# Six token buffers, a later residual load, earlier activation tables, later lower halves and a 20-turn loop in an image tower with routed experts

## The chip, the cores and the metric

One core of a Trainium2 chip runs the whole program as one launch. The metric is the device time of an execution in microseconds (us); three executions of the kernel before were timed, and one more was taken with the profiler. A difference of about 0.2% is the smallest that such runs can tell from no change.

## The reference

The input is 64 images of 96x96x3 in float32. The tower has three parts, and each residual is kept:

```python
h = patchify(x, 16) @ W_proj.T + b_proj + pos_emb          # 64 images x 36 patches, 256 wide
h = h + attn(layernorm(h))                                 # one block: delta rule, then an inner layer
h = h + ffn(layernorm(h))                                  # two rounds of routed experts

def attn(x):
    n = layernorm(x, w1, b1)
    q, k = l2norm(silu(n @ Wq)), l2norm(silu(n @ Wk))      # 8 heads of 128
    v, beta, alpha = silu(n @ Wv), sigmoid(n @ Wb), sigmoid(n @ Wa)
    S_t = a_t (I - b_t k_t k_t^T) S_{t-1} + b_t k_t v_t^T  # per head, over 36 tokens
    x = x + (S_t^T q_t for all heads) @ Wo
    return x + gelu(layernorm(x, w2, b2) @ W1 + b1) @ W2 + b2

def ffn(z):
    for _ in range(2):                                     # LOOPS
        zn = rmsnorm(z, w)
        the two best of 8 experts by softmax(zn @ router_w), weights made to sum to 1
        z = z + sum over the two: weight * (silu(zn @ w1[e]) * (zn @ w3[e])) @ w2[e]
    return z
```

There are 2304 tokens, so each round sends 4608 rows of 256 numbers through an expert with an inner width of 512.

## The kernel before

The program is written by hand for each engine: TensorE (PE) multiplies, VectorE (DVE), ScalarE (ACT) and GpSimd (POOL) do the rest, SyncE (SP) starts most transfers. Each engine runs its own list in the order in which the code issues it, and engines wait for one another through counting semaphores. Nothing is scheduled by a tool: the order of the work is the order of the lines. To keep float32 accuracy every operand of a product is held as two float16 halves, a high one (ACT, a rounded copy) and a low one (DVE or POOL, the rest), and each product is three matmuls (high by high, low by high, high by low).

`phase_tokens` projects the patches. `phase_attend` runs over eight units of eight images (UNITS). It makes the queries, keys and their products first, and DVE solves the triangular systems of the delta rule in four batches. Then, unit by unit, PE mixes the values (L545), projects them (`out_project`), turns the rows over (L565) and runs the inner layer in eight chunks (`feed_up` at L585, `feed_down` at L597). Around it DVE takes the residual (`residual`, L1007), normalizes (`second_norm`, L1015), makes the low halves of the heads (`heads`, L989) and of the inner chunks (`feed`, L1026). ACT makes the high halves: `heads` (L709), `values` (silu at L699, copy at L703), `feed` (gelu at L728, copy at L731). POOL makes the low halves of the values (L832) and the roots (`rstd`, L817). Silu and gelu need different tables in ACT, which an instruction ACT_TABLE_LOAD brings.

Units 5, 6 and 7 also split the first 18 of 24 pieces of expert weights (`E_UNITS = {5: (0, 5, 6), 6: (6, 11, 13), 7: (13, 18, 18)}`): ACT the high half (`expert_hi`, L764 and L766), DVE the low half (`expert_lo`, L1062 and L1065). SP stores both halves to memory (`expert_out`, L1184 and L1185) and loads the next raw piece into the buffer (`expert_in`, L1180). There are five raw buffers (EB), so piece t+5 is loaded once the low half of piece t is made. Of a unit's three numbers the first two bound the pieces whose low halves DVE makes ahead of `residual`; those from the second to the third come later in the unit. SP's list after pieces of unit u also holds `load_unit(u + 2)` (eight loads, L1145) and `store_rows` (L1164, L1165).

`phase_moe` does two rounds. A round sums squares, scales every row (`normed` on ACT) into a stage buffer and stores it to a table `zn_d` in memory (`rows_out`, six stores of 384 KB); there are two stage buffers, the first halves of the two `wide` tiles. Meanwhile DVE and PE work out which token stands in which place (`slots`, `route`; the last of it is L1697), with spins on PE in between, matmuls whose results nobody uses (L1392). Then POOL gathers the rows of 43 tiles of 128 places, each of one expert (L1358), once all six stores have landed and the places are known; PE runs the 43 turns: turn the rows over (L1451), up (two times twelve matmuls, L1461), turn over (L1471), down (twelve matmuls, L1481); POOL scatters the results (L1368). SP then loads them back (L1339) and DVE adds the pairs (`combine`). In round 0 SP also loads the residual `h` (L1333, six loads of 384 KB), which the second round needs.

On PE 40 of the 43 turns are a hardware loop (L1511) of four turns a pass; the last three are written out. The loop of turns, and the wait that a stage buffer has:

```python
with nc.tensor.Fori(0, (Q - 3) // 4) as i:          # L1511
    e = expert(i * 4)
    for r in range(4):
        e = turn(i * 4 + r, r % 2, e, (r + 2) % 4, i + (r + 2) // 4, True, True)
...
b = u % 2                                            # normed(r, u), L1549
if u >= 2:
    act.wait_ge(zn_stored[b], 16 * (u // 2) + since(r)(zn_stored[b]))
```

Of the kernel before, what the change touches and what calls it, by code (L numbers as in the profile page):

```python
# [6 lines left out]
ACT = mybir.ActivationFunctionType  # L7
# [9 lines left out]
D = 256  # L17
# [369 lines left out]
def phase_attend(nc, m):  # L387
# [13 lines left out]
    with ExitStack() as own:  # L401
# [39 lines left out]
        at_h, at_l = (g[:].rearrange("p a b c -> p (a b c)").bitcast(F16).rearrange("p (f t) -> p f t", t=UT) for g in gsb)  # L441
        ht_h, ht_l = (w[0][:, 0:KD * UT].rearrange("p (k t) -> p k t", t=UT) for w in (m.qk_hi, m.qk_lo))
        x2, n_tok = m.pos, m.bproj[:].rearrange("p (j d) -> p j d", d=D)
        out_ps, fed_ps = (m.ps[0:TT, b:b + 2, :].rearrange("p b n -> p (b n)")[:, 0:TPU * D] for b in (6, 4))
        nt_ps = m.ps[:, 6:8, 0:UT]
        FC = F // 128
# [205 lines left out]
        def _(act):  # L652
# [116 lines left out]
            for u in range(UNITS):  # L769
                if u in E_UNITS:  # L770
                    for t in range(E_UNITS[u][0], E_UNITS[u][2]):
                        expert_hi(t)
                if u + 1 < UNITS:
                    heads(u + 1)
                if u == 0:
                    values(2, 0, VH // 2)
                rows_over(u)
                if u + 2 < UNITS:
                    values(u + 2, VH // 2 if u == 0 else 0, VH)
                feed(u)  # L780
# [82 lines left out]
        def _(dve):  # L863
# [210 lines left out]
            for u in range(UNITS):  # L1074
                late = at_b == LATE and u >= 2
                if u in E_UNITS:
                    for t in range(E_UNITS[u][0], E_UNITS[u][1]):
                        expert_lo(t)
                residual(u)
                if u == 0:  # L1080
                    heads(1)
                second_norm(u)
                if u in E_UNITS:
                    for t in range(E_UNITS[u][1], E_UNITS[u][2]):
                        expert_lo(t)
                if 1 <= u < UNITS - 1:
                    heads(u + 1)
                if u + 2 >= UNITS:
                    rows_over(u)
                if u >= 1:  # L1090
                    rows_done(u - 1)
                if u + 2 < UNITS:
                    rows_over(u)
                if u >= 1:
                    last_norm(u - 1)
                if late or u == 0:
                    at_b, at_k = solve(at_b, at_k, 4.5)
                feed(u)
                if u == 0:
                    at_b, at_k = solve(at_b, at_k, 13.0)  # L1100
                    assert at_b == LATE
                elif at_b == LATE:
                    at_b, at_k = solve(at_b, at_k, 6.5 if u < SOLVE_UNITS else 13.0)
                assert u < SOLVE_UNITS or at_b > LATE
# [114 lines left out]
def phase_moe(nc, m):  # L1219
# [3 lines left out]
    with ExitStack() as own:  # L1223
# [9 lines left out]
        ss, ssv, rms = sb("ss", [128, RT], F32), sb("ssv", [128, RT], F32), sb("rms", [128, RT], F32)  # L1233

        wide = [sb(f"wide{i}", [128, TPU * 2 * D], F32) for i in range(2)]
        stage = [w[:, 0:TPU * D].rearrange("p (j d) -> p j d", d=D) for w in wide]
        scratch = [sb(f"scratch{i}", [128, D], F32) for i in range(3)]
        zt = [sb(f"zt{i}", [128, KD, RU_ROWS], F32) for i in range(2)]
        logit, ex = sb("logit", [128, RT, E], F32), sb("ex", [128, RT, E], F32)
# [31 lines left out]
        si = [cut(4 * D + p * FE, FE) for p in range(2)]  # L1271
        g = [cut(4 * D + 2 * FE + p * FE, FE) for p in range(2)]
        assert 4 * D + 4 * FE <= 3 * PIECE
        BACKS = 4
        EARLY_WIDE = 4
        assert LATE_PIECES == RU and EARLY_PIECES >= 2 * E
# [33 lines left out]
        def _(sp):  # L1310
# [17 lines left out]
            for r in range(LOOPS):  # L1328
                stood = since(r)
                if r == 0:  # L1330
                    sp.wait_ge(m.h_stored, 16 * UNITS)
                    for w in range(RU):
                        sp.dma_start(spread(m.wide_h[:, w, :]), m.wide_rows(m.h_d)[w]).then_inc(h_loaded, 16)  # L1333
                for p in range(2):
# [54 lines left out]
        def _(pe):  # L1389
# [34 lines left out]
            def slots(r):  # L1424
# [5 lines left out]
                for n, (c, t0) in enumerate(STEPS):  # L1430
# [3 lines left out]
                                                start=(n == 0 and t == 0), stop=(n == len(STEPS) - 1 and t == TC - 1))  # L1434
                    last.then_inc(spread_used, 1)
                    spin(XT, 1)
                spin(XT, 8)

            def loop(r):
                stood = since(r)  # L1440

                def expert(q):
                    return nc.tensor.value_load(table[0:1, bass.ds(q, 1)], min_val=0, max_val=E - 1)
# [44 lines left out]
                if r == 0:  # L1488
                    pe.wait_ge(w_loaded, 16 * 4)
                    pe.wait_ge(w_lo, ONE + LATE_PIECES)  # L1490
                for q in range(2):
                    rows_over(q, q, 0)
                e0 = expert(0)
# [13 lines left out]
                    return e_next  # L1507


                assert (Q - 3) % 4 == 0  # L1510
                with nc.tensor.Fori(0, (Q - 3) // 4) as i:  # L1511
                    e = expert(i * 4)
                    for r in range(4):
                        e = turn(i * 4 + r, r % 2, e, (r + 2) % 4, i + (r + 2) // 4, True, True)
                e = turn(Q - 3, 0, expert(Q - 3), 2, (Q - 3) // 4, True, True)
                e = turn(Q - 2, 1, e, 0, 0, False, True)
                turn(Q - 1, 0, e, 0, 0, False, False)
# [11 lines left out]
        def _(act):  # L1529
# [17 lines left out]
                last.then_inc(sq_act, 1)  # L1547

            def normed(r, u):  # L1549
                b = u % 2  # L1550
                if u >= 2:
                    act.wait_ge(zn_stored[b], 16 * (u // 2) + since(r)(zn_stored[b]))
                for j in range(TPU):
                    last = nc.scalar.activation(stage[b][:, j, :], m.wide_n[:, u, j * D:(j + 1) * D], ACT.Copy, scale=rms[:, u * TPU + j:u * TPU + j + 1])
                last.then_inc(zn_ready, 1)

            def rows_out(r, u):
                act.wait_ge(zn_ready, u + 1 + since(r)(zn_ready))
                act.dma_start(zn_rows[u], stage[u % 2]).then_inc(zn_stored[u % 2], 16)

            def loop(r):
                stood = since(r)
# [353 lines left out]
```

## Time and profile before

| | |
|---|---|
| median of 3 runs | 1182.36 us (1182.18 to 1184.72) |
| the profiled execution | 1183.68 us, its span 1181.9 us |
| busy share: PE, DVE, ACT, POOL | 84%, 60%, 48%, 39% |
| chain that ended last: PE, DMA, DVE | 36%, 4%, 3% |
| its largest lines | PE L1461 19%, PE L1481 9%, PE L1471 3%, DMA zn_d 2% |
| PE instructions recorded | 8366 |

The profile is of one execution. Busy shares are means over very unlike stages: up to about 623 us the attention units, then the experts, in which a stretch before each loop of turns leaves PE idle. The chain of waits is followed back from the end, so a stage is on it when nothing could have ended the program sooner there. In the timelines a number in brackets is the idle time of the engine before the row, with what ended it; behind an x stands how many instructions a row stands for. A row with SPq or ACTq is a start of transfers, and its time is that of the starts.

### The profile page before, as it was taken

The page shows a single profiled execution, that of the slowest core. Times are in us where ns is not written, and L with a number is a line of the kernel's source. Part 1 is how long each engine was busy: PE and PEld are TensorE (multiplying, and loading weights), DVE is VectorE, ACT ScalarE, POOL GpSimd, SP SyncE. Part 2 cuts the span into 40 slices and gives each one's busy share as a digit, 9 for nine tenths or more (in the row PEclk, how much of TensorE's full clock was granted, in tenths as well). Part 3 has the DMA queues.
Part 4 walks back from the last instruction along what each step waited for, and adds up shares of the span by engine and source line. Part 5 has one row for each costly group of instructions (what it writes and reads, how often), then busy time and mean ns, then how long its engine had stood idle before and what let it go on. Part 6 is the DMA issues. An engine that isn't in the chain of part 4 may idle for free. (4 is left out here: it accounts for less than half of the span.)

```text
span 1181.9 us, 24583 instructions
## 1 busy us (share of the span) xinstructions
PE 994.4 (84%) x8366; PEld 705.8 (60%) x8367; DVE 711.3 (60%) x1899; ACT 562.8 (48%) x1126; POOL 456.4 (39%) x352
## 2 busy tenths in 40 slices
PE   6979998978878988999887379999996589999990
PEld 5856555544657865887775146666664356666660
DVE  6745569988568686866756434444445744444445
ACT  4549887756464557378635233323323433233320
POOL 5740084652774425332212034434430155344420
PEclk9989999989889998999989579999998689999996
DMA  6403412132101011354558811111114211111116
GB/s 226 138 18 80 133 45 77 43 96 56 51 12 35 10 43 33 124 183 136 214 166 305 315 54 54 58 56 53 58 49 174 85 50 53 58 53 53 58 44 249
DMA packets 87410, 112.32 MB, mean 95 GB/s; under 512 B 48896, under 2 KB 62816, under 8 KB 86304
## 3 DMA queue, kind: packets, MB, share of 16 engines
q1 hardware_dynamic: 71104, 77.40, 20.0%
q0 software_dynamic: 8256, 22.56, 6.1%
q10 hardware_dynamic: 7968, 11.27, 2.8%
q8 instruction: 51, 0.84, 0.3%
q14 instruction: 31, 0.25, 0.1%
HBM read 70.51 MB, written 40.69 MB: 94 GB/s over the span
## 5 line engine op out<-in xcount | busy, mean ns | idle before, releaser
L1368 POOL DMA_INDIRECT y_d<-e_ys,e_target x86 | 84.9, 988 | 223.9 <-DVE e_ys L1744 220.1
L1575 ACT ACTIVATE e_gt_h<-ps 128x512 f16<-128x512 f32 x86 | 51.3, 597 | 226.3 <-PE ps L1471 226.3
L1461 PE MATMUL ps<-experts_hi,e_xt_h 128*128 x344 | 132.1, 384 | 0.7 <-ACT e_xt_h L1566 0.5
L1461 PE MATMUL ps<-experts_hi,e_xt_l 128*128 x344 | 132.0, 384 | 0.0
L1461 PE MATMUL ps<-experts_lo,e_xt_h 128*128 x344 | 131.8, 383 | 0.0
L1732 DVE SCALAR_TENSOR_TENSOR e_raw<-ps,e_raw 128x512 f32<-128x512 f32 x86 | 59.5, 692 | 101.3 <-PE ps L1461 101.3
L1358 POOL DMA_INDIRECT e_raw<-zn_d,e_token x86 | 83.7, 973 | 71.1 <-DMA zn_d<-e_wide 30.6
L1736 DVE TENSOR_TENSOR e_gt_l<-ps,e_gt_h 128x512 f16<-128x512 f32 x86 | 59.5, 692 | 66.4 <-ACT e_gt_h L1575 66.4
L1481 PE MATMUL ps<-experts_hi,e_gt_h 128*128 x344 | 93.8, 273 | 3.1 <-DVE e_gt_l L1736 3.1
L1481 PE MATMUL ps<-experts_hi,e_gt_l 128*128 x344 | 93.8, 273 | 0.0
L1481 PE MATMUL ps<-experts_lo,e_gt_h 128*128 x344 | 93.8, 273 | 0.0
L832 POOL TENSOR_TENSOR wall_lo<-g_qks,wall_hi 108x512 f16<-108x512 f32 (+1 forms) x48 | 67.0, 1403 | 27.2 <-ACT wall_hi L703 24.6
L1570 ACT ACTIVATE e_raw<-ps 128x512 f32<-128x512 f32 x86 | 51.4, 597 | 53.8 <-PE ps L1461 53.8
L479 PE MATMUL ps<-nt_hi,wall_hi 128*128 128x288 f16 x256 | 75.2, 294 | 0.0
L817 POOL TENSOR_TENSOR rstd<-vareps,minus_half 96x3 f32<-96x3 f32 x16 | 15.8, 988 | 153.1 <-DVE vareps L1001 153.0
L479 PE MATMUL ps<-nt_hi,wall_lo 128*128 128x288 f16 x256 | 74.6, 292 | 0.0
L479 PE MATMUL ps<-nt_lo,wall_hi 128*128 128x288 f16 x256 | 74.4, 291 | 0.0
L925 DVE TENSOR_TENSOR g_square<-g_square,g_prod 128x64 f32<-128x64 f32 (+35 forms) x276 | 73.5, 309 | 0.1
L921 DVE TENSOR_TENSOR g_prod<-g_square 128x64 f32<-128x64 f32 (+35 forms) x276 | 72.6, 305 | 0.5
L1744 DVE TENSOR_SCALAR e_ys<-ps 128x256 f32<-128x256 f32 x86 | 36.5, 425 | 55.4 <-PE ps L1481 55.4
L709 ACT ACTIVATE g_ot_h<-ps 128x288 f16<-128x288 f32 x64 | 24.7, 410 | 81.8 <-PE ps L545 81.5
L873 DVE TENSOR_TENSOR qk_lo<-g_qks,qk_hi 128x576 f16<-128x576 f32 x64 | 50.5, 790 | 20.3 <-ACT qk_hi L669 18.1
(262 smaller groups left out, 2866.5 us busy)
## 6 DMA issues: line engine op xcount, KB each, us to landing
t_xin<-x_dram SPq DMA_DIRECT2D x8, 864.0 KB, 4.7
e_wide<-y_d SPq DMA_DIRECT2D x8, 768.0 KB, 5.6
gram_d<-g_gsb SPq DMA_DIRECT2D x128, 40.5 KB
g_gram<-gram_d SPq DMA_DIRECT2D x4, 1296.0 KB, 6.1
g_square<-experts_dram SPq DMA_DIRECT2D x10, 512.0 KB, 6.6
experts_hi<-ehi_d SPq DMA_DIRECT2D x2, 2304.0 KB, 16.0
zn_d<-e_wide ACTq DMA_DIRECT2D x12, 384.0 KB, 2.4
g_w_out<-rest_dram ACTq DMA_DIRECT2D x16, 256.0 KB, 2.8
```

The source lines that it names most:

```text
L479: last = nc.tensor.matmul(m.ps[:, 2 * p + c, 0:UT], a, b, start=(i == 0), stop=(i == len(terms) - 1))
L832: nc.gpsimd.tensor_tensor(v_l[g][0:rows, half * 512:half * 512 + 512], vs[half][0:rows, :], v_h[g][0:rows, half * 512:half * 512 + 512], A ...
L921: link(nc.vector.tensor_tensor(share, wt(b)[:, s, s:SEQ].unsqueeze(1).to_broadcast([128, c1 - c0, n]), at(b)[:, c0:c1, s].unsqueeze(2).to_ ...
L925: ins = nc.vector.tensor_tensor(wt(b)[:, c0:c1, s:SEQ], wt(b)[:, c0:c1, s:SEQ], share, ALU.subtract)
L1358: nc.gpsimd.indirect_dma_start(xs[q % 4][:], None, m.zn_d, bass.IndirectOffsetOnAxis(ap=token[:, q:q + 1], axis=0)).then_inc(gathered[q % ...
L1368: nc.gpsimd.indirect_dma_start(m.y_d, bass.IndirectOffsetOnAxis(ap=target[:, q:q + 1], axis=0), ys[q % 2][:], None).then_inc(scattered[q % ...
L1461: last = nc.tensor.matmul(m.ps[:, 2 * p + c, :], x, w[:, bass.ds(e * (KD * FE) + k * FE, FE)], start=(n == 0), stop=(n == 3 * KD - 1))
L1481: last = nc.tensor.matmul(m.ps[:, Y, 0:D], x, w[:, bass.ds(e * (FE // 128 * D) + f * D, D)], start=(n == 0), stop=(n == 3 * FE // 128 - 1))
L1570: nc.scalar.activation(si[p][:], m.ps[:, 2 * p, :], ACT.Silu, scale=1.0 / WS).then_inc(silu_ready, 1)
L1575: nc.scalar.activation(gt_h[:], m.ps[:, GT, :], ACT.Copy).then_inc(gt_hi, 1)
L1732: nc.vector.scalar_tensor_tensor(g[p][:], m.ps[:, 2 * p + 1, :], 1.0 / WS, si[p][:], ALU.mult, ALU.mult).then_inc(g_ready, 1)
L1736: nc.vector.tensor_tensor(gt_l[:], m.ps[:, GT, :], gt_h[:], ALU.subtract).then_inc(gt_lo, 1)
```

## The change

There are six edits, and all arithmetic stays as it is.

1. ACT runs silu on one column of a constant tile into the new `table_touch` in units 1 to 5, behind the weight pieces and ahead of `heads(u + 1)`.
2. DVE makes the low halves of the pieces from the second to the third bound (piece 5 in unit 5, pieces 11 and 12 in unit 6) behind `feed(u)` and no longer behind `second_norm(u)`. SP's list is the same.
3. `stage` has six buffers (four halves of `wide`, two cuts of `raw`), and `normed` doesn't wait for a store.
4. In round 0 SP's six loads of `h` also wait until PE has turned over the rows of four tiles, so they start in the loop of turns.
5. PE ends `slots` with three spins and not eight; eight spins stand in `loop`, behind the waits for places and weights and ahead of the first rows.
6. The loop on PE holds 20 turns a pass, so a round has two passes and not ten.

```diff
@@ phase_attend, ACT
                     for t in range(E_UNITS[u][0], E_UNITS[u][2]):
                         expert_hi(t)
+                if u >= 1 and u + 2 < UNITS:
+                    nc.scalar.activation(table_touch[:], m.minus_half[:, 0:1], ACT.Silu)
                 if u + 1 < UNITS:
                     heads(u + 1)
@@ phase_attend, DVE
                 second_norm(u)
-                if u in E_UNITS:
-                    for t in range(E_UNITS[u][1], E_UNITS[u][2]):
-                        expert_lo(t)
                 if 1 <= u < UNITS - 1:
                     heads(u + 1)
...
                 feed(u)
+                if u in E_UNITS:
+                    for t in range(E_UNITS[u][1], E_UNITS[u][2]):
+                        expert_lo(t)
@@ phase_moe
-        stage = [w[:, 0:TPU * D].rearrange("p (j d) -> p j d", d=D) for w in wide]
+        stage = [a.rearrange("p (j d) -> p j d", d=D) for a in [w[:, i * TPU * D:(i + 1) * TPU * D] for w in wide for i in range(2)] +
+                 [cut(i * TPU * D, TPU * D) for i in range(2)]]
@@ phase_moe, SP
                     sp.wait_ge(m.h_stored, 16 * UNITS)
+                    sp.wait_ge(xt_ready, 4 + stood(xt_ready))
@@ phase_moe, PE
-                spin(XT, 8)
+                spin(XT, 3)
...
                     pe.wait_ge(w_lo, ONE + LATE_PIECES)
+                spin(XT, 8)
                 for q in range(2):
                     rows_over(q, q, 0)
...
-                with nc.tensor.Fori(0, (Q - 3) // 4) as i:
-                    e = expert(i * 4)
-                    for r in range(4):
-                        e = turn(i * 4 + r, r % 2, e, (r + 2) % 4, i + (r + 2) // 4, True, True)
+                TURNS = 20
+                with nc.tensor.Fori(0, (Q - 3) // TURNS) as i:
+                    e = expert(i * TURNS)
+                    for r in range(TURNS):
+                        e = turn(i * TURNS + r, r % 2, e, (r + 2) % 4, i * (TURNS // 4) + (r + 2) // 4, True, True)
@@ phase_moe, ACT
             def normed(r, u):
-                b = u % 2
-                if u >= 2:
-                    act.wait_ge(zn_stored[b], 16 * (u // 2) + since(r)(zn_stored[b]))
                 for j in range(TPU):
-                    last = nc.scalar.activation(stage[b][:, j, :], m.wide_n[:, u, j * D:(j + 1) * D], ACT.Copy, scale=rms[:, u * TPU + j:u * TPU + j + 1])
+                    last = nc.scalar.activation(stage[u][:, j, :], m.wide_n[:, u, j * D:(j + 1) * D], ACT.Copy, scale=rms[:, u * TPU + j:u * TPU + j + 1])
```

DVE in unit 6, before: behind `second_norm(6)` the low halves of pieces 11 and 12 (their buffers are called wall_lo and nt_hi here, tiles that are free by then), then `heads(7)`, the rows of unit 5 and `feed(6)`.

```order
L1015 SCALAR_TENSOR_TENSOR bproj<-pos,mv,rstd 96x256 x3
L1062 SCALAR_TENSOR_TENSOR wall_lo<-g_gram,norm_ws,wall_hi 128x512 x2
L1062 SCALAR_TENSOR_TENSOR nt_hi<-g_square,norm_ws,nt_hi 128x512 x2
L989 SCALAR_TENSOR_TENSOR g_ot_l<-ps,g_ot_h 128x288 x8
L1021 TENSOR_TENSOR qk_lo<-wp_hi,qk_hi 128x576
L1031 SCALAR_TENSOR_TENSOR h<-ps,h 96x768
```

And the same place now, up to the first pieces of unit 7:

```order
L1018 SCALAR_TENSOR_TENSOR bproj<-pos,mv,rstd 96x256 x3
L992 SCALAR_TENSOR_TENSOR g_ot_l<-ps,g_ot_h 128x288 x8
L1024 TENSOR_TENSOR qk_lo<-wp_hi,qk_hi 128x576
L1034 SCALAR_TENSOR_TENSOR h<-ps,h 96x768
...
L1041 SCALAR_TENSOR_TENSOR n<-h,mv,rstd 96x256 x3
L1029 TENSOR_TENSOR g_gsb<-g_sq,g_gsb 128x288 x8
L1065 SCALAR_TENSOR_TENSOR wall_lo<-g_gram,norm_ws,wall_hi 128x512 x2
L1065 SCALAR_TENSOR_TENSOR nt_hi<-g_square,norm_ws,nt_hi 128x512 x2
L1065 SCALAR_TENSOR_TENSOR nt_lo<-g_square,norm_ws,nt_lo 128x512 x2
```

The two piece rows moved from ahead of the heads to behind the last inner chunk; nothing else on DVE moved but piece 5 in the same way in unit 5.

ACT between two units, before: the end of `feed`, the heads, the rows, and the table load right before the first silu.

```order
L731 ACTIVATE g_gsb<-g_sq 128x288
L709 ACTIVATE g_ot_h<-ps 128x288 x8
L715 ACTIVATE wp_hi<-ps,ln 128x288 x2
L719 ACTIVATE qk_hi<-wp_hi 128x576
L699 ACT_TABLE_LOAD
L699 ACTIVATE g_qks<-ps 108x512
```

And now:

```order
L732 ACTIVATE g_gsb<-g_sq 128x288
L775 ACT_TABLE_LOAD
L775 ACTIVATE g_table_touch<-minus_half 128x1
L710 ACTIVATE g_ot_h<-ps 128x288 x8
L716 ACTIVATE wp_hi<-ps,ln 128x288 x2
L720 ACTIVATE qk_hi<-wp_hi 128x576
L700 ACTIVATE g_qks<-ps 108x512
```

The table load and the one-column silu stand ahead of the heads, in five units. On PE the listing has 6,383 instructions before and 8,033 now: the 16 more turns in each of the two loops.

## Rows read from the trace of the kernel before

**Rows 1.** The chain of waits: start, us, what; the last store of the table, round 0.
```profile
678.77 2.41 DMA zn_d<-e_wide
```
**Rows 2.** DMA queues from 655 to 661 us: packets, MB, share of 16 engines.
```profile
q1 hardware_dynamic: 106, 2.49, 97.5%
q10 hardware_dynamic: 79, 0.08, 3.8%
```
**Rows 3.** DMA from 662 to 668 us: all packets and their sizes.
```profile
DMA packets 2153, 2.16 MB, mean 361 GB/s; under 512 B 93, under 2 KB 2150, under 8 KB 2150
```
**Rows 4.** Timelines of SP, DVE, POOL and PE at the start of round 0.
```profile
648.47 16.04 SPq L1333 DMA_DIRECT2D h<-h_d  x6
...
665.68 0.19 DVE L1697 TENSOR_SCALAR e_token<-e_token 128x43 uint32<-128x43 uint32 x1
...
682.06 1.23 POOL L1358 DMA_INDIRECT e_raw<-zn_d,e_token  x1 [30.55 <-DMA zn_d<-e_wide]
...
685.49 0.66 PE L1451 MATMUL ps<-ident,e_raw 128*128 128x128 f32 x2 [17.65 <-DMA e_raw<-zn_d,e_token]
```
**Rows 5.** The chain in the loop of round 0: the first twelve up matmuls of a turn.
```profile
694.73 2.59 PE ps L1461 x12
...
708.39 2.59 PE ps L1461 x12
...
713.58 2.59 PE ps L1461 x12
...
878.00 2.59 PE ps L1461 x12
```
**Rows 6.** DMA queues: the whole span (q8), then from 714 to 884 us (its only queue).
```profile
q8 instruction: 51, 0.84, 0.3%
...
q0 software_dynamic: 3408, 9.31, 17.5%
```
**Rows 7.** The chain's first up matmuls of round 0, and DVE behind them.
```profile
688.29 4.69 PE ps L1461 x12
...
693.10 0.69 DVE L1732 SCALAR_TENSOR_TENSOR e_raw<-ps,e_raw 128x512 f32<-128x512 f32 x1 [0.77 <-PE ps L1461]
```
**Rows 8.** Timelines of ACT and POOL around the silu tables of units 4 and 5.
```profile
496.23 1.28 ACT L699 ACT_TABLE_LOAD   x1
...
528.26 1.51 ACT L709 ACTIVATE g_ot_h<-ps 128x288 f16<-128x288 f32 x4 [4.54 <-PE ps L545]
...
498.86 7.76 POOL L832 TENSOR_TENSOR wall_lo<-g_qks,wall_hi 108x512 f16<-108x512 f32 x6 [0.62 <-ACT wall_hi L703]
```
**Rows 9.** Timelines of SP and ACT: loads and stores of units 5 and 6.
```profile
531.59 5.64 SPq L1145 DMA_DIRECT2D wbd<-w_d  x8
...
554.19 0.34 SPq L1184 DMA_DIRECT2D ehi_d<-wall_hi  x1
...
559.59 1.33 ACT L764 ACTIVATE wall_hi<-g_gram,norm_ws 128x512 f16<-128x512 f32 x2 [1.97 <-DMA g_gram<-experts_dram]
562.18 1.34 ACT L764 ACTIVATE nt_hi<-g_square,norm_ws 128x512 f16<-128x512 f32 x2 [1.26 <-DMA g_square<-experts_dram]
```
**Rows 10.** Timeline of DVE in units 5 to 7.
```profile
552.75 1.42 DVE L1062 SCALAR_TENSOR_TENSOR wall_lo<-g_gram,norm_ws,wall_hi 128x512 f16<-128x512 f32 x2 [0.77 <-ACT wall_hi L764]
...
568.34 2.10 DVE L989 SCALAR_TENSOR_TENSOR g_ot_l<-ps,g_ot_h 128x288 f16<-128x288 f32 x5
...
586.13 0.46 DVE L1026 TENSOR_TENSOR g_gsb<-g_sq,g_gsb 128x288 f16<-128x288 f32 x1 [0.40 <-ACT g_gsb L731]
...
592.47 1.22 DVE L1065 SCALAR_TENSOR_TENSOR nt_hi<-g_square,nt_hi 128x1024 f16<-128x1024 f32 x1
593.61 0.95 DVE L1007 SCALAR_TENSOR_TENSOR pos<-ps,n 96x768 f32<-96x768 f32 x1
```
**Rows 11.** Waits of PE from 560 to 605 us: in total, times, longest.
```profile
PE ps L545 <- DVE g_ot_l L989: 4.5, 1, 4.5
PE ps L565 <- DVE bproj L1015: 2.4, 1, 2.4
```

More of the change, by code:

```diff
@@ L443, in phase_attend @@
         x2, n_tok = m.pos, m.bproj[:].rearrange("p (j d) -> p j d", d=D)
+        table_touch = sb("table_touch", [128, 1], F32)
         out_ps, fed_ps = (m.ps[0:TT, b:b + 2, :].rearrange("p b n -> p (b n)")[:, 0:TPU * D] for b in (6, 4))
@@ L1273, in phase_moe @@
         assert 4 * D + 4 * FE <= 3 * PIECE
+        stage = [a.rearrange("p (j d) -> p j d", d=D) for a in [w[:, i * TPU * D:(i + 1) * TPU * D] for w in wide for i in range(2)] +
+                 [cut(i * TPU * D, TPU * D) for i in range(2)]]
+        assert len(stage) == RU
         BACKS = 4
@@ L1507, in turn @@
                     return e_next
-                assert (Q - 3) % 4 == 0
-                with nc.tensor.Fori(0, (Q - 3) // 4) as i:
-                    e = expert(i * 4)
-                    for r in range(4):
-                        e = turn(i * 4 + r, r % 2, e, (r + 2) % 4, i + (r + 2) // 4, True, True)
+                TURNS = 20
+                assert (Q - 3) % TURNS == 0 and TURNS % 4 == 0
+                with nc.tensor.Fori(0, (Q - 3) // TURNS) as i:
+                    e = expert(i * TURNS)
+                    for r in range(TURNS):
+                        e = turn(i * TURNS + r, r % 2, e, (r + 2) % 4, i * (TURNS // 4) + (r + 2) // 4, True, True)
                 e = turn(Q - 3, 0, expert(Q - 3), 2, (Q - 3) // 4, True, True)
@@ L1558, in rows_out @@
                 act.wait_ge(zn_ready, u + 1 + since(r)(zn_ready))
-                act.dma_start(zn_rows[u], stage[u % 2]).then_inc(zn_stored[u % 2], 16)
+                act.dma_start(zn_rows[u], stage[u]).then_inc(zn_stored[u % 2], 16)
             def loop(r):
```

## The prediction, made before the changed kernel ran

> **What bounds the kernel now.** I read the page first: PE is busy for 84% of the span, and the lines of the turns of the experts lead the chain of waits. So the question for each edit is whether it stands in a stage where PE works without a pause, or in one where PE waits, and for whom. The chain then shows two such places. In the loop of round 0 it runs from 694.73 to 878.00 us through nothing but PE: the first up matmuls of a turn follow one another [rows 5], and a step in which the loop jumps back is longer (708.39 to 713.58, 5.19 us) than a plain one. Ahead of that loop the chain is made of stores of the token table, the last of which takes 2.41 us [rows 1]. The timelines say the same from the other side: the places are known at 665.87 us, yet POOL's first gather waits until 682.06 for the stores, and PE takes its first rows at 685.49 [rows 4]. The DMA views tell why. From 655 to 661 us the queue of the weights moves 106 packets with 2.49 MB and the queue of the stores 79 packets with 0.08 MB [rows 2]: big and small packets take turns, so the stores crawl. From 662 to 668 us nearly every packet is below 2 KB and the rate is 0.36 MB a microsecond [rows 3]; by then the loads of h, started from 648.47 on [rows 4], share it. Last I read the timelines of units 5 to 7, where DVE and PE wait around the pieces of weights [rows 8 to 11].
>
> The sum is made against the profiled execution, 1183.68 us (span 1181.9); it lies 1.32 above the median of the runs, and that is taken off at the end.
>
> **Stores and buffers (edits 3 and 4).** All six stages are now written without a wait, so up to six stores can stand in the queue, and the h loads no longer share the queues. The six hold 2.36 MB (six of 384 KB). Until 662 us they get no more than before, about 0.08 MB in 6 us [rows 2]. Then 2.28 MB at 0.36 a microsecond [rows 3] are 6.3 us, so the last lands at 668.3. From the last landing (678.77 + 2.41 = 681.18) to PE's first rows it is now 4.31 us [rows 1, 4], and I leave that: 672.6 and not 685.5, a gain of 12.9. What is late next is the places, known at 665.87 with 3.43 us from gather to PE: 669.3, so the gain is at most 16.2. At the least, stores go one by one at 2.41 each as the last one does alone [rows 1]: 14.0 us behind 662 for what is left, 676.0, PE at 680.3, a gain of 5.2. I take the middle value, since the loads of h are of the same size and of the same small packets, and several of them in flight together reach that rate [rows 3]. The h loads themselves now fall into the loop, where the one queue in use takes 17.5% of the engines' time [rows 6]; 2.36 MB more at the rate above are 6.6 us of one stretch, while four gathers stand ahead of PE. I put them at 0, with up to +3 if a scatter or gather is late.
>
> **The loop (edit 6).** Between 694.73 and 878.00 us lie 39 steps of 40 turns, nine of them with a jump back [rows 5]. Nine at 5.19 leave 136.6 us for 30 plain ones, 4.55 each, so a jump costs 0.64. Of nine a round one stays: 16 times 0.64 is 10.2 us less, the second round taken as the first; nothing hides it, as the chain has only PE there. The jump that stays goes back over five times as much code. No code packet came while the four-turn loop ran: all the packets of that stretch are on another queue [rows 6]. A packet of code takes 0.3% of 16 engines' 1181.9 us over 51, which is 1.1 us [rows 6]. I charge one for each of the two jumps, 2.2, which leaves -8.0; the ends are -10.2 (none) and -3.2 (3.5 us each: a packet and a landing of 2.41 [rows 1]). The Trainium skill, "Runtime: NRT & Kernel Launch", section "Instruction fetch mechanics", says that prefetch is sequential and that a taken branch to a target outside the current two pages waits until the page is fetched. The quiet code queue under the short loop agrees with that, and for the long loop it speaks for the dearer end.
>
> **Spins (edit 5).** The up matmuls at the start of round 0 take 4.69 us where the same twelve take 2.59 in the loop [rows 5, 7]. Spins right ahead of the first rows may save that 2.1, but DVE's gating stood only 0.77 us behind PE [rows 7], so -0.5, between 0 and -2.1. The spins themselves lie in PE's wait of 17.65 us for the first gather [rows 4].
>
> **Table loads (edit 1).** A load takes 1.28 us, and ACT waits 4.54 for PE's mix at the place where the touch of unit 5 now stands [rows 8], which hides it. But the values go on to POOL, whose first low half waited for ACT by 0.62 us [rows 8] in unit 4; before that POOL was busy itself, so no more than this can come through there. I take two such waits for the five units, -1.3; the ends are 0 and five full loads, -6.4.
>
> **Late pieces (edit 2).** The edit aims at PE's waits of 4.5 us for DVE's heads, which stand behind pieces 11 and 12, and of 2.4 us for DVE's rows [rows 11]. What is queued behind the moved rows is SP: in its list the store of piece 5 and all that follows. The first low half behind `feed(5)` is now that of piece 5; it needs no wait for ACT and is done at 552.75 - 0.77 + 1.42 = 553.4 us [rows 10]. SP starts its two stores and a load (some 1.2, at 0.34 and a little more each), the eight loads of unit 7 (5.64) and two row stores (some 0.9), and comes to piece 6 at 561.2, which was stored at 554.19 [rows 9]. From that store to the next raw piece on ACT it is 5.4 us, and 2.6 to the one after [rows 9], so pieces 11 and 12 reach ACT at 566.6 and near 568, and no longer at 559.59 and 562.18. ACT's high half of piece 12 (1.34) ends at 569.4, its first head follows (0.4), and DVE's heads start near 569.8 instead of 568.34 [rows 10]: +1.4, so the wait is not removed, only handed from DVE to the load. In unit 7 it is worse. With F for the end of `feed(6)`, 586.59, the residual starts now at F + 7.0 (593.61, [rows 10]). After the change pieces 11 and 12 are done behind F, at +1.4 and +2.7; the loads of pieces 16 and 17 wait for these low halves and reach ACT at F + 6.8 and F + 9.4 by the same 5.4 and 2.6; high and low half of piece 17 take some 1.3 and 1.2 [rows 9, 10], and DVE's residual is behind them at F + 11.9: 4.9 later. PE already waits for that chain [rows 11], so all of it counts. Together +6.3; at best both waits go, -6.8, at worst the pieces land one spacing later still, +8.5.
>
> **Sum.** -12.9 - 8.0 - 0.5 - 1.3 + 6.3 = -16.4: 1167.3 for the profiled execution, 1166.0 on the median.
>
> **Rivals.**
> - The late pieces work as meant: the store of piece 5 costs SP nothing that counts and both waits go. Then -6.8 takes the place of +6.3, which gives 1152.9. The two waits for DVE speak for it; SP's order, in which the unit's loads stand behind that store, speaks against it. Chance 0.10.
> - The dearer jump: each of the two waits for a packet and its landing, 3.5 us, which gives 1170.8. For it: the longer body; against it: no such fetch is seen in any row here. The page of the skill named above would make this the rule. Chance 0.20.
> - The stores gain little: ACT's starts block once a few stores are in flight, as SP's six h starts did, which took 16.04 us [rows 4], and the stores go one by one. The gain is 5.2 instead of 12.9: 1173.7. In that case the buffers don't do what they say, since the queue and not the buffer held ACT. Chance 0.12.
> - Slower: the unrolled code comes in behind PE. 51 packets served 6,383 listed instructions on PE; the new body's 20 turns, about 103 instructions for every two turns by the difference of the listings (1,650 for 32), are 1,032, run twice in each of two rounds: 4,128, or 33 packets. At 1.1 us each and nothing hidden that is +36: 1202. It decides once a packet stalls PE for 0.5 us (16.4 over 33). Against it: PE went through all the straight code of the attention units in the same way, and the page's chain puts only 2% on issue. Chance 0.04.
>
> **Numbers.** The forecast has 0.54. From 1156 to 1172 it takes in the forecast with its unknown ends (most of the table loads, the cheaper jump, +3 for the h loads) and the dearer jump; outside lie most of the first, third and last rival, some 0.2. A change under 0.2% (2.4 us) can hardly be told from none. The gains of the loop and of the stores come from different stages, so that both must fail, or the code must stall, for it not to be faster: faster 0.94, same 0.02, slower 0.04.
>
> **What would show it.** Right, in the profile after: no wait on ACT between the six scalings of round 0, the last store landing some 7 us behind the weights and PE's first rows some 13 us earlier against the end of the attention units; steps of 4.55 us but for one in 20; table loads ahead of the heads; PE's wait in unit 6 with a load or ACT as its releaser, and a longer one in unit 7 behind the residual. Wrong: waits of PE inside the 20 turns with code packets beside them, a gather that still starts over 14 us behind the places, or PE's waits in units 6 and 7 gone.

## The result, and the profile after

The median went from 1182.98 to 1169.59 us; the ratio of the runs is 0.9892, with a 95% interval from 0.9864 to 0.9921. That is 1.1% faster, inside the range and with the sign that was forecast, and 3.6 us above the forecast time of 1166.0. The profiled execution of the changed kernel took 1174.14 us, the longest of its four, so the two profiled executions are only 9.5 us apart where the medians are 13.4 apart; what the unprofiled executions did in those 4 us no trace tells. The smallest step that can be told from none is also larger than the 0.2% taken from three executions: single executions of the kernel before, taken again beside the later runs, lie between 1177.70 and 1188.43 us.

The page of the changed kernel, its span, PE's busy time and the queue of code:

```profile
span 1172.4 us, 24463 instructions
...
PE 991.7 (85%) x8372; PEld 707.6 (60%) x8373; DVE 713.2 (61%) x1899; ACT 563.4 (48%) x1131; POOL 454.8 (39%) x352
...
q8 instruction: 70, 1.15, 0.4%
```

PE is no busier in microseconds; there were 51 packets of code [rows 6] and there are 70. To see where the time went I took the same events in both traces and the stretch from each to the next; the last work is the last addition on DVE:

| stretch in the profiled executions, us | before | after | difference |
|---|---|---|---|
| start to the end of `feed(5)` on DVE | 551.98 | 548.06 | -3.9 |
| from there to the start of `residual(7)` | 41.63 | 52.46 | +10.8 |
| to the first scaling of round 0 | 57.94 | 56.14 | -1.8 |
| to PE's first rows of round 0 | 33.94 | 22.74 | -11.2 |
| to the first down matmul | 11.66 | 11.07 | -0.6 |
| to the last down matmul of round 0 | 197.26 | 192.32 | -4.9 |
| to the first down matmul of round 1 | 62.62 | 62.99 | +0.4 |
| to the last down matmul of round 1 | 198.12 | 199.41 | +1.3 |
| to the end of the last work | 23.99 | 24.41 | +0.4 |

**Start of round 0.** The timelines of DVE, POOL and PE, the rows that answer to [rows 4], and from the chain the start of the last store (667.69) with the time to its landing:

```profile
670.81 0.18 DVE L1702 TENSOR_SCALAR e_token<-e_token 128x43 uint32<-128x43 uint32 x1
...
676.41 1.23 POOL L1364 DMA_INDIRECT e_raw<-zn_d,e_token  x1 [19.78 <-DMA zn_d<-e_raw]
...
679.40 0.69 PE L1457 MATMUL ps<-ident,e_raw 128*128 128x128 f32 x2 [6.38 <-DMA e_raw<-zn_d,e_token]
```

```profile
667.69 7.83 DMA zn_d<-e_raw
```

The gather stood 16.2 us behind the places before (665.87 to 682.06) and stands 5.4 behind them now (670.81 + 0.18 to 676.41). The transfers from 668 to 673 us, just behind the weights, belong to the stores alone:

```profile
DMA packets 1910, 1.90 MB, mean 380 GB/s; under 512 B 79, under 2 KB 1909, under 8 KB 1909
...
q10 hardware_dynamic: 1906, 1.87, 106.1%
```

In the kernel before, the stretch of [rows 3], from 662 to 668 us, belonged mostly to the loads of h (q1), with the stores on q10:

```profile
q1 hardware_dynamic: 1872, 1.89, 90.8%
q10 hardware_dynamic: 280, 0.27, 12.8%
```

**Units 5 to 7.** The waits of PE from 555 to 612 us, which answer to [rows 11]:

```profile
PE ps L546 <- ACT g_ot_h L710: 8.0, 1, 8.0
PE ps L566 <- DVE bproj L1018: 7.9, 1, 7.9
```

4.5 us for DVE became 8.0 for ACT, and 2.4 for DVE's rows became 7.9. Timelines of SP, ACT and DVE show the chain, in the order of the list: SP's store of piece 5, the loads of unit 7, the store of piece 6; ACT's waits for pieces 11, 12, 16 and 17; the low half of piece 11 and the residual of unit 7 on DVE.

```profile
549.41 0.32 SPq L1187 DMA_DIRECT2D ehi_d<-g_w_out  x1
...
550.75 4.09 SPq L1148 DMA_DIRECT2D wbd<-w_d  x8
...
555.83 0.67 SPq L1187 DMA_DIRECT2D ehi_d<-wall_hi  x1
...
563.59 1.33 ACT L765 ACTIVATE wall_hi<-g_gram,norm_ws 128x512 f16<-128x512 f32 x2 [7.86 <-DMA g_gram<-experts_dram]
566.17 1.33 ACT L765 ACTIVATE nt_hi<-g_square,norm_ws 128x512 f16<-128x512 f32 x2 [1.24 <-DMA g_square<-experts_dram]
...
594.69 1.06 ACT L767 ACTIVATE wall_hi<-g_gram 128x1024 f16<-128x1024 f32 x1 [3.58 <-DMA g_gram<-experts_dram]
598.29 1.06 ACT L767 ACTIVATE nt_hi<-g_square 128x1024 f16<-128x1024 f32 x1 [2.54 <-DMA g_square<-experts_dram]
...
587.84 1.41 DVE L1065 SCALAR_TENSOR_TENSOR wall_lo<-g_gram,norm_ws,wall_hi 128x512 f16<-128x512 f32 x2
...
600.52 0.94 DVE L1010 SCALAR_TENSOR_TENSOR pos<-ps,n 96x768 f32<-96x768 f32 x1
```

**The jump back.** Steps are taken here from the first down matmul of a turn to that of the next. In round 0 the step with the jump takes 5.25 us, like those of before [rows 5]; from 783 to 872 us, the second pass, there is no packet of code, and the only queue is

```profile
q0 software_dynamic: 1776, 4.85, 17.5%
```

In round 1 the step takes 12.14. The chain around it (the x12 of L1467 are all the up matmuls of a turn, two times six and not two times twelve):

```profile
1029.90 2.59 PE ps L1467 x12
1032.49 1.31 PE ps L1487 x12
1033.80 5.41 issue
1039.21 1.08 PE ps L1477 x4
1040.29 0.43 PE ps L1457 x2
1040.72 3.92 PE ps L1467 x12
```

PE waits for nothing that a semaphore shows. The queues from 1033 to 1045 us have three packets of code; six more follow from 1045 to 1131 us, so this pass is fetched again to its end, and no later step of it is above 4.56 us until the written-out turns:

```profile
q0 software_dynamic: 144, 0.39, 11.9%
q8 instruction: 3, 0.05, 1.7%
```

And the stretches around the jump, with PE's busy time and the granted clock in the columns behind the length:

```profile
1028.00:1033.50 5.50, 5.50 (x41) 1.00 0.21 60
1033.50:1039.20 5.70, 0.30 (x3) 0.76 0.23 65
1039.20:1043.20 4.00, 3.99 (x13) 0.50 0.00 0
1043.20:1052.00 8.80, 8.80 (x60) 1.00 0.10 32
```

The granted clock is 1.00 (2.4 GHz) until PE falls idle, and PE comes back at 0.50 (1.2 GHz): the up matmuls take 3.92 instead of 2.59 us. So the stall has two parts, 5.4 us of standing and some 2 of slow work.

### The profile page after: what moved, and what is told of

Same layout as the page of the kernel before. It is cut to its first block and busy times, and to the rows that moved or that the text cites. A ratio compares the mean times of both kernels' runs of the same rounds, so it can differ in the third digit from the quotient of the medians.

```text
span 1172.4 us, 24463 instructions
## 1 busy us (share of the span) xinstructions
PE 991.7 (85%) x8372; PEld 707.6 (60%) x8373; DVE 713.2 (61%) x1899; ACT 563.4 (48%) x1131; POOL 454.8 (39%) x352
## 3 DMA queue, kind: packets, MB, share of 16 engines
q8 instruction: 70, 1.15, 0.4%
## 5 line engine op out<-in xcount | busy, mean ns | idle before, releaser
L1467 PE MATMUL ps<-experts_hi,e_xt_h 128*128 x344 | 132.3, 385 | 0.9 <-ACT e_xt_h L1571 0.9
L1467 PE MATMUL ps<-experts_lo,e_xt_h 128*128 x344 | 132.1, 384 | 0.0
L1467 PE MATMUL ps<-experts_hi,e_xt_l 128*128 x344 | 132.0, 384 | 0.0
L666 ACT ACTIVATE g_qks<-ps 128x576 f32<-128x576 f32 x64 | 41.5, 649 | 41.1 <-DVE qk_lo L876 23.0
```

What stands on the lines that cost most here:

```text
L1467: last = nc.tensor.matmul(m.ps[:, 2 * p + c, :], x, w[:, bass.ds(e * (KD * FE) + k * FE, FE)], start=(n == 0), stop=(n == 3 * KD - 1))
```

## The experiments

All twelve start from the changed kernel. "Corrected" means that the start of `residual(0)`, which wanders by several us between profiled executions, is taken off both sides. It doesn't remove everything: up to the end of `feed(5)` the kernels that are alike there still differ by some 2 us (226.7 to 228.6 behind `residual(0)`).

**Edit 2 undone.**

```diff
                 second_norm(u)
+                if u in E_UNITS:
+                    for t in range(E_UNITS[u][1], E_UNITS[u][2]):
+                        expert_lo(t)
...
                 feed(u)
-                if u in E_UNITS:
-                    for t in range(E_UNITS[u][1], E_UNITS[u][2]):
-                        expert_lo(t)
```

> The changed kernel with the late pieces back behind second_norm (edit 2 undone, all else kept). Theory (the late pieces cost, by SP's order in unit 5 and by the loads that wait for the low halves in unit 7): PE's waits of 8.0 us in unit 6 and 7.9 in unit 7 shrink to those of the kernel before, near 4.5 and 2.4, the residual of unit 7 starts some 9 to 10 us sooner than in the changed kernel, and the median is 1169.6 - 9 = 1160 to 1162 us. Rival (the waits have another cause, the earlier tables for instance, which bring PE to the mix of unit 7 sooner and only lengthen the wait): the residual of unit 7 is under 4 us sooner, 1166 or more.

Median 1164.09 us, ratio 0.9837 (0.9814 to 0.9860), against 0.9892 for the whole change. The waits of PE from 555 to 612 us:

```profile
PE ps L546 <- DVE g_ot_l L992: 5.8, 1, 5.8
...
PE ps L566 <- DVE bproj L1018: 2.4, 1, 2.4
```

The wait in unit 7 is exactly that of before [rows 11], the residual of unit 7 starts 8.7 us sooner, and `rows_done(7)` starts 10.0 sooner (corrected 7.5 and 8.8). Edit 2 costs 8.8 us up to there in the corrected traces. The residual misses the expected 9 to 10, the wait in unit 6 is 5.8 and not near 4.5, and the median falls by 5.5, not to the expected 1160 to 1162, though it is below the rival's 1166. Corrected, edit 2 gains 2.9 in unit 5, where piece 5 no longer stands ahead of the heads, loses 4.8 from there to the end of unit 6, 5.6 to the residual of unit 7, and 1.3 behind it.

**No jump, and shorter jumps.** `TURNS = 40` and `TURNS = 8` in place of 20.

> The changed kernel with 40 turns a pass, so that no jump back is left. Theory (a far jump waits for code that is no longer there, as in round 1 of the changed kernel, where PE stood 5.4 us and its clock fell; straight code is brought ahead of PE): every step of the 40 turns is 4.55 us, code packets appear about every 13 us in both loops, and the time is less by the two jumps' excess, 0.7 + 7.6 = 8.3 us in a profiled execution; the median falls by 4 to 8, to 1162 to 1166. Rival (straight code of this length stalls PE now and then): steps over 5 us without a jump, median 1170 or more.

> The changed kernel with 8 turns a pass: four jumps a round, over a body that is 0.4 of the one of 20 turns. Theory (code of this length stays, so no code packet comes inside the loop once it is entered): each jump costs 0.64 to 0.72 as with four turns, together 4 x (0.64 + 0.72) = 5.4 us over straight steps, against 8.3 in the profiled execution of the changed kernel: about 3 us less there, and within 3 of it on the median, 1167 to 1171. Rival (any jump over more than four turns waits for code): eight steps of 7 us or more and a median over 1180.

With 40 turns the median is 1165.15 (ratio 0.9842, 0.9824 to 0.9860), and no step of either round is above 4.6 us ahead of the written-out turns. Code comes in all along, 7 packets from 783 to 872 us, and none stops PE:

```profile
q0 software_dynamic: 1872, 5.11, 18.8%
q8 instruction: 7, 0.11, 0.5%
```

The profiled execution is 7.7 us shorter than that of the changed kernel, near the expected 8.3, the median only 4.4. With 8 turns the median is 1169.71 (0.9892, 0.9871 to 0.9912), the same as with 20; the four jumps take 5.13 to 5.24 us a step in round 0 and 5.23 to 5.42 in round 1, and the two loops of the profiled execution take 3.0 us less than with 20, as expected. From 740 to 870 us, over three jumps, the only queue in use is again that of gathers and scatters:

```profile
q0 software_dynamic: 2709, 7.43, 18.4%
```

So a jump costs 0.6 to 0.9 us where no code packet comes with it, and the rival "any jump over more than four turns waits for code" falls. The 20 turns fetch seven packets a pass (in round 0 from 683.98 to 768.30 us), so 8 turns are some three. The Trainium skill, "Runtime: NRT & Kernel Launch", section "Instruction fetch mechanics", states that a taken branch out of a window of two pages of 16 KiB, the size of a code packet here (1.15 MB over 70), waits for a fetch. Here a jump over three pages and, in round 0, one over seven cost no packet; the measurement decides. The same section of the Trainium skill gives PE 128 KiB of instruction memory, which is eight such pages. A body of seven that sits differently against the page borders in the two rounds would fit once and not the other time. All eight profiled kernels with 20 turns show it so (5.17 to 5.26 in round 0, 11.39 to 13.65 in round 1), but no run with 20 turns moved the body in memory by more than the few spins of edit 5 undone, so this cause is argued and not shown.

**Edit 1 undone**: the line of the touch taken out.

> The changed kernel without the silu of a column (edit 1 undone). Theory (the table load was on the way of PE through values and gelu, 3.5 us in five units up to unit 5): feed(5) ends some 3.5 us later than in the changed kernel, and half or more of it is lost again, since the pieces then set the end of unit 6: the median is 1170 to 1173. Rival (the load stood in slack, and feed(5) ended sooner for the later piece 5): feed(5) within 1 us, the median within 1 of 1169.6.

Median 1174.15, ratio 0.9940 (0.9916 to 0.9964). Corrected, `feed(5)` ends 2.5 us later than with the touch, and at `rows_done(7)` 1.6 of it is left. The theory holds with a smaller size; the median is 1.2 us above what was expected. Edits 1 and 2 don't simply add here: undone one at a time they are worth 2.5 and 2.9 us at `feed(5)`, together 3.5 against the kernel before, where each alone gives 0.7 and 1.0. With some 2 us between like kernels, how much of that is wander stays open. The waits of PE from 360 to 530 us, of the changed kernel and then of this one, say where it lies:

```profile
PE ps L586 <- ACT g_sq L729: 9.8, 6, 3.3
PE ps L546 <- DVE g_ot_l L992: 6.9, 2, 3.8
PE ps L586 <- ACT g_qks L700: 1.3, 4, 0.4
```

```profile
PE ps L586 <- ACT g_sq L729: 8.5, 5, 3.0
PE ps L586 <- ACT g_qks L700: 6.6, 6, 4.7
PE ps L546 <- DVE g_ot_l L990: 3.8, 2, 2.0
```

PE's inner layer waits for ACT's silu (g_qks) to clear the banks: 6.6 us without the touch, 1.3 with it. Most of it comes back as longer waits for the heads (6.9 for 3.8) and the gelu (9.8 for 8.5): the three sums differ by 0.9 us only, so these rows don't show the whole of the 2.5.

**Edits 3 and 4 undone, one at a time.**

```diff
-        stage = [a.rearrange("p (j d) -> p j d", d=D) for a in ...six...]
+        two = [w[:, 0:TPU * D].rearrange("p (j d) -> p j d", d=D) for w in wide]
+        stage = [two[u % 2] for u in range(RU)]
...
+                if u >= 2:
+                    act.wait_ge(zn_stored[u % 2], 16 * (u // 2) + since(r)(zn_stored[u % 2]))
```

> The changed kernel with two stage buffers again and the wait of normed for a store (edit 3 undone, the late loads of h kept). Theory (both edits carry the gain at the start of round 0, the buffers by keeping more than two stores in flight): the last store and PE's first rows of round 0 come 2 to 4 us later against the start of round 0 than in the changed kernel, where the rows start 22.7 us behind the first scaling; nothing changes in round 1; 1170 to 1174 us on the median. Rival (the buffers do nothing, since the starts on ACT's queue blocked for 4.4 us anyway, and the late loads of h gave it all): within 1 us of 22.7.

```diff
                     sp.wait_ge(m.h_stored, 16 * UNITS)
-                    sp.wait_ge(xt_ready, 4 + stood(xt_ready))
```

> The changed kernel without the wait of the h loads for four tiles (edit 4 undone, six stages kept). Theory (the h loads share the small-packet rate of some 0.37 MB a microsecond with the stores): with 2.36 MB more to move the last store lands up to 6 us later, PE's first rows of round 0 start 26 to 29 us behind the first scaling instead of 22.7; 1172 to 1176 us. Rival (six stores in the queue get their share whatever else runs): under 24.

From the first scaling to PE's first rows: 33.9 us before, 28.5 with two stages, 28.0 with early h loads, 22.7 with both edits. Each is worth about 5.5, and they add. The rivals fall. For two stages 2 to 4 were expected; it is 5.7, and in round 1, where nothing was expected, the gather comes 1.4 us later behind the places. Medians 1179.28 (0.9979, 0.9960 to 0.9998) and 1179.33 (0.9964, 0.9948 to 0.9980), both above what was expected: they are 9.7 us above the changed kernel's, of which these stretches give 5.7 (some 7 with round 1) and 5.3; the rest no trace tells. With early h loads the two queues share 672 to 685 us by halves:

```profile
q1 hardware_dynamic: 2390, 2.36, 51.7%
q10 hardware_dynamic: 2312, 2.27, 49.7%
```

With two stages the transfer engines stand idle between stores, and nearly the same bytes take from 664 to 679 us:

```profile
DMA packets 2318, 2.32 MB, mean 154 GB/s; under 512 B 109, under 2 KB 2315, under 8 KB 2315
```

The halves are what the Trainium skill, "DMA: Bandwidth & Descriptors", section "Queues, rings and completion order", says: an engine goes round its queues packet by packet. The crawl of [rows 2], 106 packets against 79 with thirty times the bytes, is that rule with unequal packets: counts near each other, bytes thirty to one.

**SP's order, and the place of pieces 11 and 12.** In the first, SP starts the loads of unit 7 and the row stores of unit 3 ahead of the store of piece 5; in the second, DVE makes pieces 11 and 12 behind `rows_done(5)`.

```diff
                 for t in range(t0, t1):
+                    if t == 5:
+                        load_unit(u + 2)
+                        store_rows(u - 2)
                     expert_out(t)
...
-                if u + 2 < UNITS:
-                    load_unit(u + 2)
-                store_rows(u - 2)
+                if u != 5:
+                    store_rows(u - 2)
```

> The changed kernel with SP's eight loads of unit 7 and the row stores of unit 3 ahead of the store of piece 5 instead of behind it; DVE's order is the changed one. Theory (SP's order holds back pieces 11 and 12 in unit 6): PE's wait of 8.0 us in unit 6 falls under 3, feed(6) ends 4 to 5.5 us sooner than in the changed kernel, the wait of 7.9 in unit 7 stays, since it hangs on the loads behind feed(6): 1164 to 1166 us. Rival (the pieces come late because the store of piece 5 itself is late): the wait in unit 6 stays over 6.

```diff
                 if u >= 1:
                     rows_done(u - 1)
+                if u == 6:
+                    for t in range(E_UNITS[u][1], E_UNITS[u][2]):
+                        expert_lo(t)
...
                 feed(u)
-                if u in E_UNITS:
+                if u in E_UNITS and u != 6:
```

> The changed kernel with the low halves of pieces 11 and 12 behind rows_done(5), between the heads and the inner chunks of unit 6, and no longer behind feed(6). Theory (the loads of pieces 16 and 17 wait for these low halves, and the residual of unit 7 for them): PE's wait of 7.9 us in unit 7 falls to about 2.4, the residual of unit 7 starts 7 us behind feed(6) and no longer 12.6, feed(6) itself 0 to 1.5 us later: 1164 to 1167 us. Rival (the wait in unit 7 follows from the late pieces 6 to 12 of unit 6 as a whole): the residual stays over 10 us behind feed(6).

SP's order: PE's wait in unit 6 is 2.4 us and no longer for ACT, `feed(6)` ends 9.1 us sooner (corrected), more than the 4 to 5.5 expected; the wait in unit 7 stays (8.4). Its waits from 555 to 612 us:

```profile
PE ps L566 <- DVE bproj L1018: 8.4, 1, 8.4
...
PE ps L546 <- DVE g_ot_l L992: 2.4, 1, 2.4
```

Pieces 11 and 12 earlier: the wait in unit 6 stays and that in unit 7 falls to 2.4; the residual starts 7.0 us behind `feed(6)` instead of 12.6.

```profile
PE ps L546 <- ACT g_ot_h L710: 9.2, 1, 9.2
...
PE ps L566 <- DVE bproj L1018: 2.4, 1, 2.4
```

So the two losses have the two causes that the prediction named, and each edit takes away one alone. The medians, 1168.73 (0.9883, 0.9848 to 0.9919) and 1169.17 (0.9884, 0.9843 to 0.9926), are above the expected 1164 to 1166 and 1164 to 1167, hardly below the changed kernel's 1169.59. The profiled executions are 5.7 and 5.8 us shorter than its own (corrected 4.7 and 3.5): one repaired wait doesn't show clear of the spread of four executions.

**Candidates.** The first has SP's new order, pieces 11 and 12 behind `rows_done(5)` and 40 turns; the second is edit 2 undone and 40 turns; the third is SP's new order, pieces 11 and 12 back behind `second_norm(6)` and 40 turns.

> A candidate: SP's loads of unit 7 ahead of the store of piece 5, pieces 11 and 12 between the heads and the inner chunks of unit 6, 40 turns a pass, all else as in the changed kernel. Theory (the three losses lie in different places and add): PE's waits in units 6 and 7 near 2.4 each, the residual of unit 7 some 12 to 15 us sooner than in the changed kernel, 7 to 8 us less from the jumps; 1151 to 1157 us on the median. Rival (PE's gaps move to another engine's chain in unit 6, gelu on ACT for instance): under 9 us from the pieces, 1157 or more.

> The plain candidate: the changed kernel with edit 2 undone and 40 turns a pass. Theory (both add): 1164.1 - 4 to 8 = 1156 to 1160 us. Rival (one of the two medians was low by chance): 1161 or more.

> The candidate with pieces 11 and 12 back behind second_norm(6) (piece 5 late, SP's loads of unit 7 ahead of its store, 40 turns a pass). Theory (with SP's order mended, the two pieces have reached ACT before the heads need DVE, so they cost DVE 2.8 us there and PE's wait in unit 6 is 3 to 5 us, while unit 7 is as in the kernel before): 1153 to 1159 us. Rival (the two low halves fit into DVE's own wait for the heads): no more than 2.5 us of wait in unit 6, and as fast as the other candidate.

| | median | ratio, 95% interval | profiled |
|---|---|---|---|
| SP's order, pieces mid, 40 turns | 1152.99 | 0.9762 (0.9735 to 0.9788) | 1155.05 |
| edit 2 undone, 40 turns | 1160.56 | 0.9827 (0.9799 to 0.9855) | 1153.86 |
| SP's order, pieces early, 40 turns | 1157.34 | 0.9790 (0.9764 to 0.9817) | 1156.70 |

The first beats both kernels. Its waits from 555 to 612 us:

```profile
PE ps L586 <- ACT g_sq L729: 4.3, 2, 3.2
PE ps L546 <- DVE g_ot_l L992: 2.3, 1, 2.3
...
PE ps L566 <- DVE bproj L1018: 0.7, 1, 0.7
```

Both waits are below those of the kernel before. Its residual of unit 7 starts 10.3 us sooner than in the changed kernel, corrected by `residual(5)`, up to which the two kernels are alike (9.5 by `residual(0)`). That is below the 12 to 15 expected; a wait for gelu has grown to 3.2. In the third the wait in unit 6 is 7.9 us, where 3 to 5 were expected, and no run shows why; its residual of unit 7 starts 7.8 us sooner than in the changed kernel by the same correction, 2.5 less than in the first (1.5 by `residual(0)`), about the 2.8 that the two low halves take ahead of the heads. The second's median lies between its theory (to 1160) and its rival (from 1161); it has the shortest profiled execution and a median 7 us above it, so how far it is behind the first stays open.

**Edit 5 undone**: eight spins at the end of `slots`, none in `loop`.

> The changed kernel with eight spins at the end of slots and none in loop (edit 5 undone). Theory (spins right ahead of the first rows are worth a few tenths): from PE's first rows of round 0 to its first down matmul 11.3 to 11.7 us instead of 11.1, the median within 1.5 us of the changed kernel's. Rival (the spins raise the clock for the first turn in both rounds): 2 us or more longer in a round.

Median 1173.03 (0.9913, 0.9882 to 0.9943), 3.4 above the changed kernel's where at most 1.5 were expected, with eight executions from 1163.72 to 1177.89. From the first rows to the first down matmul of round 0 it takes 12.3 us against 11.1. But the kernels with the spins in `loop` have 10.9 to 12.3 there themselves, and the kernel before has 11.66. No effect of this edit can be told from that spread.

## Why the prediction was right, and where its steps were off

- **Stores and buffers**, -12.9 forecast, -11.2 measured. The mechanism holds in all its parts: the crawl beside the weights, the rate behind them (1.87 MB in 5 us, 0.37 a microsecond, against the 0.36 of [rows 3]), and the places, known before the last store lands. The weights' big packets end some 10.3 us behind the first scaling (667 us), about as before. What was a little off is the stores' rest, 8.5 us and not 6.3: 2.19 MB pass until 673.5 us, and the last landing comes 2.0 later with only 0.08 MB more, an end that the sum left out. The step that put the h loads at 0 was right: they start at 692.70 and the steps of the loop there stay at 4.55 to 4.56. The rival by which ACT's starts block was half right: one start took 4.36 us, but the stores still reached the rate of the sum.
- **The loop**, -8.0 forecast, -4.9 in round 0 and +1.3 in round 1 measured: the step that failed is the charge of one packet for each of the two jumps ("I charge one for each of the two jumps, 2.2"). In round 0 the jump cost no packet; in round 1 it cost three packets in a row, 5.4 us of standing, and the clock. The dear rival had the right kind of event, with 3.5 us for each of two jumps; one jump had an excess of 7.6 and the other 0.7, so that its total comes near by chance. The step that takes one round for the other was wrong in this place. The plain steps, 4.55, and the excess of a jump that fetches nothing, 0.64 (0.70 in round 0), were right.
- **Late pieces**, +6.3 forecast, +8.8 measured at `rows_done(7)` with edit 1 in place. Both mechanisms were named and both were shown one at a time. For unit 7, +4.9 was forecast and 5.6 measured. For unit 6, +1.4 was forecast and 4.8 measured, but 2.9 had been gained in unit 5, which the prediction left out: piece 5 stood ahead of DVE's heads there as well. The +1.4 also has a slip: by its own spacing of 2.6, piece 12 reaches ACT at 569.2 and not near 568, which makes it +2.6.
- **Table loads**, -1.3 forecast, -2.5 at `feed(5)` and -1.6 at the end of the units. The step that bounded the gain by POOL's wait of 0.62 [rows 8] was wrong: PE's wait for ACT to clear the banks shrank by 5.3, and the prediction had looked at POOL alone.
- **Spins**, -0.5 forecast, -0.6 in the profiled pair, within the spread: not decided.

The sum was 16.4 us and the profiled executions are 9.5 apart. By the table of stretches, the 6.9 between them lie in the loop (4.4: round 1's jump lost 5.3, round 0 gave 0.9), in the stores (1.7) and in the two stretches behind the rounds (0.8), for which nothing was forecast. Up to the first scaling the table has +5.1 where edits 1 and 2 together were forecast at +5.0: taken one at a time the two measured +8.8 and -1.6, which don't add to that, so it is luck that the sums meet. Luck helps the number at the end as well: the profiled execution is 6.8 us above its forecast of 1167.3, just outside the range moved by the same 1.3, and the median comes within 3.6 because the other three executions were some 5 us faster, which no trace explains. The rival of a dearer jump was the right one of the four for what it named; the slower rival, straight code behind PE, fell with the 40 turns.

## What to carry to other kernels

When late work is moved back on one engine, look first at the queue that stores its result: everything behind that store in the queue's list moves with it. Here eight loads for another unit turned the wait of 4.5 us that was to be saved into one of 8.0. Look next at what waits for the moved work itself: the loads of two later pieces did, and PE's wait of 2.4 us became 7.9. Small stores beside big loads went about packet for packet here, so let the loads that nobody needs wait, and let enough stores stand in the queue for the moment when the big packets end. When a loop is unrolled, unroll it wholly or check the code packets at the jump in every place where the loop stands: the same body jumped for 0.7 us in one round and 7.6 in the next, while no jump over 8 turns was above 0.9.

## What the runs showed of the hardware

- A jump back over some three and seven packets of code fetched nothing in one place, and the seven-packet body was fetched again in another: 5.4 us of standing with three packets of some 1.1 us each, then a granted clock of 0.50 in place of 1.00 until 1043.2 us.
- 80 turns of straight code (40 in each round) take one packet about every 13 us, and no step of theirs is above 4.6 us.
- Two queues of 1 KB packets share by halves at 0.36 MB a microsecond together (4.65 MB in 13 us); one alone with several stores queued gets 0.37, and the stores of two buffers, one after the other, get 0.15 with the idle time between them.
- The start of the attention units wanders: `residual(0)` began between 317.9 and 324.9 us in profiled executions of kernels that are alike up to there, so differences below some 4 us had to be read from stretches of the trace and not from medians.
